# A delta-rule stage of small TensorE products: two identity products a turn become copies over an identity, and the loops of the other engines are written out

**Trace summary.** How to read it: one execution, slowest core, us unless ns; L and a number is a source line. 1 busy time by engine, 2 the same in 40 slices (tenths; PEclk the granted TensorE clock), 3 DMA queues, 4 the chain that set the end, 5 groups by cost and what they waited for, 6 DMA issues and landing times. The chain is left out here.

```text
span 5281.9 us, 176501 instructions
## 1 busy us (share of the span) xinstructions
PE 4112.5 (78%) x73118; PEld 2462.2 (47%) x73118; DVE 3060.0 (58%) x6496; ACT 2392.0 (45%) x5497; POOL 1815.6 (34%) x2620
## 2 busy tenths in 40 slices
PE   4888888448189999995490899999947799996555
PEld 1333333348045555554380233333335689883224
DVE  5555553434366666664343777777486555515887
ACT  1555555125045555541250477777635433313443
POOL 3343433130655555550406322323012233302441
PEclk9889887579599999996795799999977799997777
DMA  2111110211100000001111111111001211162001
GB/s 73 48 49 47 49 43 19 75 51 52 39 2 2 2 2 2 2 2 36 51 52 45 50 46 43 48 43 45 13 8 66 83 40 40 23 208 69 20 24 34
DMA packets 252920, 218.05 MB, mean 41 GB/s; under 512 B 63683, under 2 KB 221316, under 8 KB 252550
## 3 DMA queue, kind: packets, MB, share of 16 engines
q1 hardware_dynamic: 244358, 196.20, 12.1%
q0 software_dynamic: 8192, 16.79, 1.0%
HBM read 139.24 MB, written 73.14 MB: 40 GB/s over the span
## 5 line engine op out<-in xcount | busy, mean ns | idle before, releaser
L687 DVE TENSOR_REDUCE l_M<-l_max_bank 128x2 f32<-128x1024 f32 (+3 forms) x1024 | 1033.5, 1024 | 600.8 <-PE l_max_bank L501 365.8
L647 ACT ACTIVATE l_probs<-l_exp_bank 128x512 f32<-128x512 f32 (+3 forms) x2048 | 953.3, 520 | 616.1 <-PE l_exp_bank L517 606.1
L517 PE MATMUL l_exp_bank<-l_QS,l_KS 49*128 49x512 bf16 (+3 forms) x2048 | 660.4, 364 | 83.8 <-ACT l_probs L647 70.3
L495 PE MATMUL l_max_bank<-l_KS,l_QS 48*128 48x512 bf16 (+3 forms) x2048 | 603.4, 369 | 70.7 <-DMA l_KS<-l_parts_dram 45.6
L479 PE MATMUL l_out_bank<-l_probs,l_V 128*32 128x256 f32 (+2 forms) x6144 | 556.3, 443 | 24.0 <-ACT l_heads_out L603 22.2
L397 POOL TENSOR_SCALAR_AFFINE_SELECT l_probs<-l_probs 128x256 f32<-128x256 f32 x512 | 209.3, 409 | 525.9 <-ACT l_probs L647 523.3
L517 PEld LDWEIGHTS l_exp_bank<-l_QS,l_KS 49*128 49x128 bf16 x2048 | 175.8, 94 | 375.3 <-ACT l_probs L647 351.2
L495 PEld LDWEIGHTS l_max_bank<-l_KS,l_QS 48*128 48x128 bf16 x2048 | 155.1, 97 | 332.8 <-issue 161.3
L871 POOL DMA_INDIRECT l_back<-main_sorted_out,l_index x128 | 122.2, 954 | 413.3 <-issue 413.3
L1826 DVE TENSOR_REDUCE l_M<-l_max_bank 128x4 f32<-128x512 f32 x256 | 175.6, 686 | 136.3 <-PE l_max_bank L1640 136.1
L436 POOL TENSOR_TENSOR l_qk<-l_qk,l_cos 128x512 f32<-128x512 f32 x32 | 40.5, 1267 | 571.8 <-ACT l_rot L621 571.8
(11 more groups left out here) (420 smaller groups left out, 10285.6 us busy)
## 6 DMA issues: line engine op xcount, KB each, us to landing
l_parts_dram<-l_parts SPq DMA_DIRECT2D x64, 384.0 KB, 2.5
l_fir_band<-in_dr_short_dram SPq DMA_DIRECT2D x16, 1024.0 KB, 6.2
l_fir_band<-in_dr_long_dram SPq DMA_DIRECT2D x16, 1024.0 KB, 8.4
l_QS<-l_parts_dram SPq DMA_DIRECT2D x128, 96.0 KB
l_KS<-l_parts_dram SPq DMA_DIRECT2D x128, 96.0 KB
l_kqv_dram<-l_in_out SPq DMA_DIRECT2D x16, 768.0 KB, 3.6
l_core_ring<-l_kqv_dram SPq DMA_DIRECT2D x48, 256.0 KB, 3.2
l_rows<-main_sorted_in SPq DMA_DIRECT2D x152, 64.0 KB, 1.8
```

The source lines that it names most:

```text
L495: return nc.tensor.matmul(max_bank[:, max_head(b, u, g) % MAX_RING, 0:W[t]], QS[64 * g:64 * g + ROWS, to, i, t * P:(t + 1) * P], KS[64 * g ...
L517: return nc.tensor.matmul(exp_bank[:, exp_head(b, u, n) % EXP_RING, Q0[kb]:T], KS[64 * g:64 * g + ROWS + 1, b.par, i, kb * P:(kb + 1) * P] ...
L647: nc.scalar.activation(probs[:, n, EXP_ORDER[h], Q0[kb]:T], exp_bank[:, e % EXP_RING, Q0[kb]:T], ACT.Exp, scale=float(D) ** -0.5).then_inc ...
L687: nc.vector.reduce_max(M[:, j % 2, col:col + 9:8], max_bank[:, m % MAX_RING:m % MAX_RING + 2, 0:W[t]], AX.X)\
```

**Old kernel.**

| | us |
|---|---|
| median of 3 runs | 5290.38 |
| lowest, highest | 5280.85, 5298.69 |
| the profiled execution | 5283.7 |
| its span, first to last instruction | 5281.9 |
| busy in it: PE, DVE, ACT, POOL | 4112.5, 3060.0, 2392.0, 1815.6 |

**Computes.**

```python
A = where(strict_lower, k_beta @ k.T, 0)          # per sequence, head and chunk, 32 x 32
attn_inv = solve_triangular(eye + A, eye, lower=True)
u, w = attn_inv @ v, attn_inv @ k_beta
def step(S, inp):                                  # over the 16 chunks of a sequence
    attn_local = where(incl_lower, q_i @ k_i.T, 0)
    u_t = u_i - w_i @ S
    o_i = q_i @ S + attn_local @ u_t
    return S + k_i.T @ u_t, o_i
```

**Patch.**

- `products(T_early, U2, eye, True)` and `products(T_late, U[1], eye, True)` go; the products into the T banks now start fresh.
- The four N tiles are filled once with the identity. In a turn DVE no longer multiplies by the mask but copies the bank over N where the mask is not zero (`copy_predicated`, the mask read as int32), so N holds I + N. The sign comes from G1, which ACT copies with scale -1.
- T2 was ACT's copy of the first identity product; it is now a DVE transpose of U2, at the end of DVE's turn, behind a wait for POOL's U2.
- ACT, POOL, DVE are written out over the 67 turns in plain Python, with constant wait values. PE has turn 0 written out, then a `Fori` over turns 1 to 66, of 16 products each. Semaphores count from 0 instead of 1, and the increments that set them up go.
- `out` has two buffers with a semaphore each.
- Waits by PE for `local_kept`, `out_kept`, `S_kept` and `T2_kept` go.

The diff, cut to its core:

```diff
-        local, w, S, u, out = slot("local"), slot("w"), slot("S"), slot("u"), slot("out")
+        local, w, S, u = slot("local"), slot("w"), slot("S"), slot("u")
+        out = s.sb("out", [P, 2, GROUP, CHUNK])
...
-            with pool.Fori(0, TURNS) as r:
-                pool.wait_ge(q_used, r + 2)
-                pool.sem_inc(waited, 1)
+            for r in range(TURNS):
+                pool.wait_ge(q_used, r + 1)
...
-            with pe.Fori(0, TURNS) as r:
-                now, before = r + 2, r + 1
+            def turn(r):
+                before, now = r, r + 1
...
                 products(late_bank, G2, U[1], True).then_inc(N_done[2], 1)
-                pe.wait_ge(U2_ready, before)
-                pe.wait_ge(T_kept[1], before)
-                pe.sem_inc(waited, 1)
-                products(T_early, U2, eye, True).then_inc(T2_done, 1)
-                pe.wait_ge(G_kept, before)
-                pe.sem_inc(waited, 1)
+                wait_positive(pe, U2_ready, before)
+                wait_positive(pe, G_kept, before)
+                held()
                 products(early_bank, G1, U2, True).then_inc(N_done[0], 1)
...
                 products(u_bank, w, S, False).then_inc(u_done, 1)
-                products(T_late, U[1], eye, True)
                 pe.wait_ge(N_kept[2], now)
-                pe.sem_inc(waited, 1)
-                products(T_late, N[2], T_[1], False).then_inc(T_done[2], 1)
+                wait_positive(pe, T_kept[1], before)
+                held()
+                products(T_late, N[2], T_[1], True).then_inc(T_done[2], 1)
...
+            turn(0)
+            with pe.Fori(1, TURNS) as r:
+                turn(r)
...
-            with act.Fori(0, TURNS) as r:
-                now = r + 2
-                act.wait_ge(T2_done, now)
-                copy(T2, T_early, T2_kept)
+            for r in range(TURNS):
+                now = r + 1
...
-                copy(G1, gram_bank, G_kept)
+                copy(G1[:, :, :], gram_bank, G_kept, scale=-1.0)
...
+            def inside(to, x, n, done):
+                v.copy_predicated(to[:, :, :], over(n).bitcast(mybir.dt.int32), x).then_inc(done, 1)
...
+            dve.wait_ge(masks_in, 16)
+            for x in N:
+                last = v.tensor_copy(x[:, :, :], over(EYE))
+            last.then_inc(cleared, 1)
+            dve.wait_ge(cleared, CLEARED)
+            for r in range(TURNS):
...
-                masked(N[2], late_bank, 3, N_kept[2])
+                inside(N[2], late_bank, 3, N_kept[2])
...
                 turn(U[1], flat(T_early), U_kept[1])
+                dve.wait_ge(U2_ready, now)
+                turn(T2, flat(U2[:, :, :]), T2_ready)
```

More of the change, by code:

```diff
@@ L2442, in _ @@
-                pe.wait_ge(qC_ready, before)
-                pe.wait_ge(out_kept, before)
-                pe.sem_inc(waited, 1)
+                wait_positive(pe, T_kept[1], before)
+                held()
+                products(T_late, N[2], T_[1], True).then_inc(T_done[2], 1)
+                wait_positive(pe, qC_ready, before)
+                held()
                 products(out_bank, qC, S, True).then_inc(q_used, 1)
                 pe.wait_ge(N_kept[0], now)
-                pe.wait_ge(T2_kept, now)
@@ L2448, in _ @@
-                pe.sem_inc(waited, 1)
-                products(T_early, N[0], T2, False).then_inc(T_done[0], 1)
+                held()
+                products(T_early, N[0], T2, True).then_inc(T_done[0], 1)
                 pe.wait_ge(U_kept[2], now)
-                pe.sem_inc(waited, 1)
+                held()
                 products(late_bank, G2, U[2], True).then_inc(N_done[3], 1)
                 pe.wait_ge(u_kept, now)
-                pe.sem_inc(waited, 1)
+                held()
                 products(S_bank, K, u, True).then_inc(S_done, 1)
@@ L2461, in _ @@
                 pe.wait_ge(T_kept[2], now)
[L2462 to L2465, removed]
+                held()
+                products(T_late, N[3], T_[2], True).then_inc(T_done[3], 1)
+                wait_positive(pe, kqvB_ready, before)
+                held()
                 products(late_bank, kqvB[:, K_ROW, :, :], kqvB[:, Q_ROW, :, :], True).then_inc(local_done, 1)
-                pe.wait_ge(kA_ready, before)
-                pe.sem_inc(waited, 1)
+                pe.wait_ge(kA_ready, now)
+                held()
                 products(gram_bank, kA, kA, True).then_inc(gram_done, 1)
@@ L2517, in masked @@
                 v.tensor_tensor(to[:, :, :], x, over(n), ALU.mult).then_inc(done, 1)
+            def inside(to, x, n, done):
+                v.copy_predicated(to[:, :, :], over(n).bitcast(mybir.dt.int32), x).then_inc(done, 1)
             def turn(to, x, done):
                 v.transpose(flat(to[:, :, :]), x).then_inc(done, 1)
-            def turns(r, last_of_group=False):
-                now = r + 2
+            for x in (U2, *U, T2, *T_):
+                last = v.memset(x[:, :, :], 0.0)
+            last.then_inc(cleared, 1)
+            for x in (local, w, S, u):
+                last = v.memset(x[:, :, :], 0.0)
+            last.then_inc(cleared, 1)
+            dve.wait_ge(masks_in, 16)
+            for x in N:
+                last = v.tensor_copy(x[:, :, :], over(EYE))
+            last.then_inc(cleared, 1)
+            dve.wait_ge(cleared, CLEARED)
+            for r in range(TURNS):
+                before, now = r, r + 1
+                item = r - LAG
                 dve.wait_ge(N_done[2], now)
-                masked(N[2], late_bank, 3, N_kept[2])
+                inside(N[2], late_bank, 3, N_kept[2])
                 dve.wait_ge(N_done[0], now)
-                masked(N[0], early_bank, 1, N_kept[0])
+                inside(N[0], early_bank, 1, N_kept[0])
                 dve.wait_ge(T_done[2], now)
@@ L2539, in turns @@
                 dve.wait_ge(N_done[1], now)
[L2540 to L2541 removed]
+                inside(N[1], early_bank, 2, N_kept[1])
+                wait_positive(dve, kqvB_ready, before)
                 turn(K, flat(kqvB[:, K_ROW, :, :]), K_ready)
```

127 lines of the change are left out of this document (47 added, 80 removed).

**Estimate beforehand.** PE's queue of small products, with its waits, was taken to bound the stage. 41.6 us gained in the turns, less 7.1 new code, 0.6 slow clock and 1.0 start, gave 32.9 off 5290.4: 5258, range 5238 to 5275.

**Outcome.** The edit saved 0.87% of the run time.

| | before | after |
|---|---|---|
| median of 5 runs, us | 5296.5 | 5245.94 |
| lowest, highest | 5280.85, 5301.51 | 5236.72, 5262.63 |
| span of the profiled execution | 5281.9 | 5244.2 |

The changed kernel takes 0.9913 of the time, 95% interval 0.9888 to 0.9939: faster by some 46 us (32 to 59). That is the difference of the means, 5293.6 and 5247.7; the medians are 50.6 apart, and 18 more executions of the kernel before, taken with the experiments, have a median of 5288.39. The forecast was 5258, its range 5238 to 5275.

A forecast was written before the change was run, and what follows sets the result against it.

The forecast's parts named there:

- The turn: PE's stream in turns 2 to 66: without two products each turn loses 0.64 us, 41.6 in all; bounds 0.57 to 0.70.
- the waits and increments that go lie beside the path: nothing: Removed waits and semaphore increments: claimed to be off the critical path, gain nothing.
- the loop's branch: End of each PE turn: 0.45 us of "issue" idle time, waiting for nothing shown, was taken for the branch.
- The masked copy: copy_predicated on DVE into the N tiles: taken as 0.29 us, like the masked multiply with the same operands.
- a second pass: Rival on DVE: the masked copy takes two passes, 0.42 us; 21.9 us gained, 5268 us; chance 0.12.
- T2: Transpose of 0.30 us at the end of DVE's turn: covered by 0.67 of branch and first product, cost 0.
- POOL's copies: Rival at the turn's end: three kqvB copies hold the T2 transpose, 0.27 us a turn; 5275 us; chance 0.06.
- The new code: PE's prologue and turns 0 and 1: eight instruction stops, turn 2 starting 7.1 us later; bounds nothing to 10.1.
- The slow clock of turn 2: PE's turn 2 now pays the lower clock that turn 1 paid before: 0.6 us lost.
- The start: Before PE's first product DVE waits for the masks and fills four N tiles: 1.0 us lost.
- turn 1's new code comes hidden: Rival in PE's turn 1: neither 7.1 nor 0.6 us is lost, 40.6 gained, 5250 us; chance 0.06.
- the written-out engines: Rival: ACT, POOL and DVE stop for code as PE does, 35 us, no gain, 5292 us; chance 0.06.

The follow-up runs named there:

- products_out: Kernel before, loops and masked multiplies kept, less the two identity products and ACT's T2 copy (T2 stays zero): ratio 0.9931, median 5251.4 us.
- eye_back: Changed kernel with the two identity products put back, their output overwritten: ratio 0.9998 to the kernel before, median 5286.58 us.
- one_loop: Changed kernel with turn 0 back in PE's loop, semaphores set to 1 ahead: ratio 0.9897 to the kernel before, median 5231.66 us.
- waits_back: Changed kernel with four long fulfilled PE waits put back (local_kept, S_kept twice, out_kept): turn 5.796 us, stage 418.5 us.
- n2_twice: Changed kernel with one more masked copy a turn, into a spare tile ahead of N[2]: turn 5.811 us.
- n0_twice: Changed kernel with one more masked copy a turn, into a spare tile ahead of N[0]: turn 5.65 us, stage 408.5 us.
- two_turns: one_loop with two turns (32 products) in PE's loop body: 5944.08 us, stage 1115.6 us, turn 16.6 us on the mean.

**Why the prediction was right, and where its steps were off.**

The direction and the mechanism held: the two products bring the time (products_out, eye_back), new code takes part of it back. The forecast was 12 too high: its terms for the turn, the new code, the slow clock and the start were off, and there was one place that it didn't look at. The range held by the mechanism: the stage alone gained 37.4 where 32.9 was forecast.

- **The turn: 0.64 forecast, 0.737 measured.** Over 65 turns 47.9 in place of 41.6. Up to N[2] T[1] the turn gained 0.59, near the 0.57 that stood as the lower bound and short of the 0.64, since N[2] T[1] comes at 1.00 and not at 0.95: PE's own stream brings it there, with N[2] ready some 0.03 earlier. The chain over N[2] comes out at 0.97 (0.55, 0.30 and 0.12), as one_loop shows, where it binds. The step that failed is "the waits and increments that go lie beside the path: nothing". PE is the bound, and a wait instruction that stands alone at the turn's start was on the path: 0.13 a turn by waits_back. The 0.45 at the turn's end, taken for the loop's branch, was partly that wait: 0.33 after.
- **The masked copy: 0.29 forecast, 0.30 measured.** The row with the same operands was the right one; a second pass was not taken. n2_twice shows that N[2] is the place where a dearer copy would have hurt, beyond some 0.03, n0_twice that N[0] has room, both as the prediction had it.
- **T2: free, as forecast.** POOL's copies don't hold the transpose.
- **The new code: 7.1 forecast, 8.3 measured.** Eight stops and eight packets, as forecast. The stops end 4.15 apart on the mean ((4233.50 - 4204.43) / 7), where 3.74 was taken from three intervals of before; 4.17 was the upper bound. **The slow clock of turn 2: 0.6 forecast, 1.4 measured** (7.06 over 5.65): the term was taken from turn 1 of before, which came behind four stops and not eight.
- **The start: 1.0 forecast, 0.7 measured.** Four fills at 0.22, one every 0.14.
- **The next stage: 0 forecast, 9.0 measured.** The sum ended where the stage ends. In the profile after, a DMA lands sooner there, and with that the clock is back with the first filters; why it lands sooner is open. These 9.0 are no merit of the forecast; without them the time would have been some 5255.
- **The range.** Its bottom is off by its own rule: 5246 less the runs' 9.5 is 5236, not 5238. Nothing hangs on it.

The rival "turn 1's new code comes hidden" gave 5250 and lies nearer to the 5246 than the forecast; the time alone would have chosen it. The eight stops refute it. The Trainium skill ("Runtime: NRT & Kernel Launch", Instruction fetch mechanics) has a crossing of 16 KiB mostly hidden; the trace disagrees, with stops of 1.81 to 2.94 at every one in PE's dense stretches of small products. The same section's room of 2048 instructions for PE fits both of these: a body of half that moves one packet in 361 us, one just over it 4.5 packets a turn (two_turns). No wait of ACT, POOL or DVE in the turns from 3 on is without a releaser in the profile, so the written-out engines did not stop for code.

**What to carry to other kernels.**

On the engine that bounds a loop, look for waits that take an instruction of their own, even if they are long fulfilled: here one cost 0.13 us a turn, nearly half a product, while waits that shared an instruction, or stood ahead of a wait that binds, cost next to nothing. A loop's body costs its first pass in new code, so peeling a turn off a loop pays that twice; setting semaphores ahead so that one body serves all turns was worth more than 10 us here. When a time fits, check whether the mechanism does, and look past the end of the changed stage: a small shift of a DMA there can decide over the clock.

**What the runs showed of the hardware that was not expected.**

- A long fulfilled wait that is an instruction of its own holds PE's next product up by 0.13 us (waits_back, in two places; 0.46 and 0.33 of idle time at the turn's end), in a stream of products that follow each other at 0.29. Two waits that joined an instruction already there moved the product behind them by 0.01.
- A masked copy of 128x128 float32 out of PSUM, with a broadcast mask, takes 0.300 us, a masked multiply 0.292; two masked copies in a row follow at 0.21.
- PE's loop body of 16 products stays in place from turn to turn; at twice that size it is brought in again on each pass, and PE then works 240.85 of 500 us, all of it at the lower clock.
- After the 5 us between two stages the granted clock stands at 0.50. Whether it was at 1.00 through the filter products went with the pause ahead of them: 0.38 to 1.41 us in eight profiles, 159 to 160 us for the stage, or 1.77 to 3.68 us in five, 166 us and more.
